# Routed down products: six matmuls of 256 columns per unit in place of two of 512 and two of 256

## The chip, the cores and the metric

One core of one Trainium2 chip runs the program. The metric is the device time of one execution in microseconds (us), the median of the runs shown. A run's time is a little longer than the span of the profiled execution, which goes from its first to its last instruction.

## The reference, cut to what matters

The tokens are x, 8 batches of 256 tokens of width 128, in fp32, with one row of 8 conditions per batch. Four layers follow one another, each added to x:

```python
x = x + cond_linear(x, cond)          # weights mixed from 8 experts, per batch
x = x + lora(x, cond)                 # base matrix and 8 rank-16 updates, per batch
x = x + moe(x, cond)                  # per batch: two chosen experts, and one shared
x = x + gated(x, cond)                # per batch: one chosen expert, 256 hidden, biases

def _gemma_mlp(x, gate_w, up_w, down_w):           # 128 -> 512 -> 128
    g = jnp.einsum('bsh,hi->bsi', x, gate_w)
    u = jnp.einsum('bsh,hi->bsi', x, up_w)
    return jnp.einsum('bsi,ih->bsh', jax.nn.gelu(g, approximate=True) * u, down_w)
```

In the third layer the two experts with the largest softmax weight are taken for each batch, their outputs are weighed and added, and the shared expert's output is added to them. The change touches the down product (`bsi,ih->bsh`) of the chosen experts.

## The kernel before

Everything is kept transposed: 128 features on the partitions, the 2048 tokens along the columns. A matmul has 128 x 128 weights and streams up to 512 columns of tokens. To hold fp32 precision with the rounded type fp32r, each operand is split into a high part (rounded) and a low part (what is left), and a product is three matmuls: high x high, high x low, low x high (`split_product`, line 300).

The first two layers are folded into one matrix per batch (`first_matrix`, `matrix`, `x2`, lines 334 to 381). The third and fourth layers are a row of *units*, and all of TensorE's work is written out by hand in the order in which it issues:

- 16 shared units (lines 513 to 526): 128 of the 512 hidden features for a pair of batches, 512 columns. Gate, up and down are three matmuls of 512 columns each.
- 32 routed units (lines 528 to 533): for batch `b = q // 4`, half `j % 2` (256 hidden features) of expert `j // 2`, with `j = q % 4`. Gate and up (`slab_up`, line 459) are two groups of six 256-column matmuls, as each has two chunks of 128 hidden features.
- 8 units of the last layer (lines 578 to 591), one per batch, with the same `slab_up`; the last of them in another order.

A unit's down product is issued three units after its gate and up (`DOWN_LAG`, line 43): after each `slab_up`, TensorE runs the down product of the third unit before. So the first three routed units are followed by shared down products, and the first three units of the last layer by routed ones.

Between them a unit goes through the other engines. ScalarE applies gelu to the gate result (`gelu`, line 626; silu in two halves in the last layer, line 689), VectorE multiplies it with the up result and the routing weight (`product`, line 926; line 1012 in the last layer), ScalarE rounds that to the high part (`round_h`, line 632) and VectorE computes the low part (`lo_h`, line 921). Both parts lie side by side in `h_pair`. For the down weights, ScalarE rounds the high part (`round_down`, line 649) and GpSimd computes the low part (`lo_down`, line 769). Gate and up weights of a unit come by a transfer on SyncE's queue (line 281), four slots deep.

The routed down product (`routed_down`, line 483) sums over the four units of a batch in one bank of `acc`; batches alternate between two banks. High and low parts of the hidden values are streamed together, 512 columns under the same high weights: the high part's result goes to the lower half of the bank and the low part's to the upper half. The low weights with the high hidden values are 256 columns for the lower half:

```python
both(0, j == 0, False)
low(0)
low(1)
both(1, False, j == 3).then_inc(down_done, 1)
```

The two halves of the bank are added to x by VectorE once per batch, after the third unit of the next batch (`add_halves`, line 942): the upper half first, then, after a semaphore of its own (`half_added`), the lower half. `round_x3` (line 950) then rounds the new x for the last layer. The down product of the last layer (`slab_down`, line 471) is two split products on one region of 256 columns, six matmuls, and is read once. The shared ones are read by `add_acc` (line 936).

Of the kernel before, what the change touches and what calls it, by code (L numbers as in the profile page):

```python
# [10 lines left out]
ALU = mybir.AluOpType  # L11
# [3 lines left out]
P = 128  # L15
B, S, D = 8, 256, 128
# [22 lines left out]
R0 = UNITS_SHARED  # L39
T0 = UNITS_SHARED + UNITS_ROUTED  # L40
W_SLOTS = 4
H_SLOTS = 4
# [27 lines left out]
def build(nc, x_first, first_in, second_in, third_in, fourth_in, x_rest, slabs_moe, slabs_l3, slabs_shared, outT):  # L70
    with ExitStack() as ctx:
        def sb(name, shape, dt=F32):
            return ctx.enter_context(nc.sbuf_tensor(name, shape, dt))
# [4 lines left out]
        def sem(name):  # L78
            return ctx.enter_context(nc.semaphore(name))
# [15 lines left out]
        x_res = sb("x_res", [P, TOKENS])  # L95
# [57 lines left out]
        dn_hi = sb("dn_hi", [P, W_SLOTS, 256], F32R)  # L153
        dn_lo = sb("dn_lo", [P, W_SLOTS, 256], F32R)
        h_act = sb("h_act", [P, 2, 512])
        place_h = sb("place_h", [P, 112])
        h_pair = sb("h_pair", [P, H_SLOTS, 2, 512], F32R)
        h_hi, h_lo = h_pair[:, :, 0, :], h_pair[:, :, 1, :]
# [18 lines left out]
        moe_hi, moe_lo = sem("moe_hi"), sem("moe_lo")  # L177
        l3_hi, l3_lo = sem("l3_hi"), sem("l3_lo")
        d_shared = [sem("d_shared0"), sem("d_shared1")]
        d_out, half_added, last_half = sem("d_out"), sem("half_added"), sem("last_half")  # L180

        dve_step, zeros_ready = sem("dve_step"), sem("zeros_ready")
        scaled_ready, bias_prod_ready = sem("scaled_ready"), sem("bias_prod_ready")
# [19 lines left out]
        down_done = sem("down_done")  # L203


        acc_read = sem("acc_read")
        wd_hi_done, wd_lo_done = sem("wd_hi_done"), sem("wd_lo_done")
# [5 lines left out]
        def acc(group, n):  # L213

            return acc_ps[:, bass.ds((group % 2) * 512, n)]
# [29 lines left out]
        def h_of(u):  # L245

            return up_ps[u % 4][:] if u < T0 else l3_up[(u - T0) % 3][:]
# [48 lines left out]
        def _(pe):  # L296
            def mm(out, lhsT, rhs, start, stop):
                return nc.tensor.matmul(out, lhsT, rhs, start=start, stop=stop)  # L298
# [128 lines left out]
            def hidden_split(u):  # L427
                pe.wait_ge(h_hi_done, u + 1)
                pe.wait_ge(h_lo_done, u + 1)

            def acc_bank_free(group):

                pe.wait_ge(acc_read, group + 1)
# [49 lines left out]
            def routed_down(q):  # L483
                b, j = q // 4, q % 4
                if j == 0:
                    acc_bank_free(PAIRS + b)
                hidden_split(R0 + q)
                pe.wait_ge(wd_hi_done, q + 1)
                pe.wait_ge(wd_lo_done, q + 1)
                slot = (R0 + q) % H_SLOTS  # L490

                def both(c, start, stop):
                    w, h = slice(c * P, (c + 1) * P), slice(c * S, (c + 1) * S)
                    return mm(acc(b, 512), dn_hi[:, q % W_SLOTS, w], h_pair[:, slot, :, h], start, stop)

                def low(c):
                    w, h = slice(c * P, (c + 1) * P), slice(c * S, (c + 1) * S)
                    mm(acc(b, S), dn_lo[:, q % W_SLOTS, w], h_hi[:, slot, h], False, False)

                both(0, j == 0, False)  # L500
                low(0)
                low(1)
                both(1, False, j == 3).then_inc(down_done, 1)


            first_x2()
            matrix(1)
# [5 lines left out]
            for u in range(1, UNITS_SHARED):  # L513
                p, c = u // 4, u % 4
# [13 lines left out]
            for q in range(UNITS_ROUTED):  # L528
                slab_up(R0 + q, q, q // 4)
                if q < DOWN_LAG:  # L530
                    shared_down(PAIRS - 1, 4 + q - DOWN_LAG)
                else:
                    routed_down(q - DOWN_LAG)
# [44 lines left out]
            for t in range(B):  # L578
                pe.wait_ge(x3_hi, t + 1)
                pe.wait_ge(x3_lo, t + 1)  # L580
                if t == B - 1:
                    last_gate_up()
                else:
                    slab_up(T0 + t, UNITS_ROUTED + t, t)
                if t < DOWN_LAG:
                    routed_down(UNITS_ROUTED + t - DOWN_LAG)
                else:
                    l3_down(t - DOWN_LAG)
# [228 lines left out]
        def _(dve):  # L817
            V = nc.vector
# [11 lines left out]
            def choose_biases():  # L830

                then(V.tensor_reduce(bias_b[:], bias_prod[:], AX_X, ALU.add))
# [88 lines left out]
            def lo_h(u):  # L921
                dve.wait_ge(h_hi_done, u + 1)
                V.tensor_tensor(h_lo[:, u % H_SLOTS, :], h_of(u),  # L923
                                h_hi[:, u % H_SLOTS, :].bitcast(F32), ALU.subtract).then_inc(h_lo_done, 1)

            def product(u, weight=None):
                k = u % 2
                dve.wait_ge(act_done, u + 1)
                dve.wait_ge(up_ready, u + 1)
                if weight is None:  # L930
                    ins = V.tensor_tensor(h_of(u), h_act[:, k, :], h_of(u), ALU.mult)  # L931
                else:
                    ins = V.scalar_tensor_tensor(h_of(u), h_act[:, k, :], weight, h_of(u), ALU.mult, ALU.mult)  # L933
                ins.then_inc(prod_done, 1)

            def add_acc(group, n, down):

                at = slice(group * n, (group + 1) * n)
                dve.wait_ge(down_done, down)
                V.tensor_tensor(x_res[:, at], acc(group, n), x_res[:, at], ALU.add).then_inc(acc_read, 1)  # L940

            def add_halves(b, down):

                at = slice(b * S, (b + 1) * S)
                dve.wait_ge(down_done, down)
                V.tensor_tensor(x_res[:, at], acc(b, 512)[:, S:2 * S], x_res[:, at], ALU.add).then_inc(half_added, 1)
                dve.wait_ge(half_added, b + 1)
                V.tensor_tensor(x_res[:, at], acc(b, S), x_res[:, at], ALU.add).then_inc(acc_read, 1)

            def round_x3(b):  # L950

                dve.wait_ge(acc_read, ACC_BIAS + PAIRS + b + 1)
                at = slice(b * S, (b + 1) * S)
                V.tensor_copy(x_hi[:, at], x_res[:, at]).then_inc(x3_hi, 1)
# [30 lines left out]
            for q in range(UNITS_ROUTED):  # L985
                b, j = q // 4, q % 4
                product(R0 + q, w_route[:, 2 * b + j // 2:2 * b + j // 2 + 1])
                lo_h(R0 + q - 1)
                if q == BIAS_DVE_Q:
                    dve.wait_ge(bias_prod_ready, 5)  # L990
                    choose_biases()
                if j == ACC_AT:
                    if b == 0:
                        add_acc(PAIRS - 1, PAIR, R0)
                    else:
                        add_halves(b - 1, R0 + 4 * b)
                if j == 3 and b > 0:
                    round_x3(b - 1)

# [6 lines left out]
            for t in range(B - 1):  # L1006
                u = T0 + t
                dve.wait_ge(up_ready, u + 1)
                for c in range(2):
                    dve.wait_ge(act_done, T0 + 2 * t + c + 1)  # L1010
                    at = slice(c * S, (c + 1) * S)
                    last = V.scalar_tensor_tensor(h_of(u)[:, at], h_of(u)[:, at], bias_b[:, 2 + c, t:t + 1],  # L1012
                                                  h_act[:, t % 2, at], ALU.add, ALU.mult)
                last.then_inc(prod_done, 1)
                lo_h(u - 1)
                if t == ACC_AT:
                    add_halves(B - 1, T0)
                if t == ACC_AT + 1:
                    round_x3(B - 1)

# [3 lines left out]
            for c in range(2):  # L1024
                dve.wait_ge(act_done, T0 + 2 * t + c + 1)
                dve.wait_ge(up_ready, u + 1 + c)
                at = slice(c * S, (c + 1) * S)
# [4 lines left out]
            for c in range(2):  # L1032
                dve.wait_ge(h_hi_done, u + 1 + c)
                h = slice(c * S, (c + 1) * S)
# [6 lines left out]
            for c in range(2):  # L1041
                h = slice(c * P, (c + 1) * P)
                at = slice(t * S + c * P, t * S + (c + 1) * P)
# [65 lines left out]
```

## Time and profile before

| what | us |
|---|---|
| median of 3 runs | 135.24 (135.14 to 135.24) |
| the profiled execution, its own time | 135.81 |
| its span, first to last instruction | 134.0 |
| TensorE busy (share of the span) | 129.9 (97%) |
| VectorE busy | 101.7 (76%) |
| ScalarE busy | 99.0 (74%) |
| GpSimd busy | 75.2 (56%) |

All times below are microseconds from the start of the span. In a timeline row the first number is the start, the second the duration; "x2" merges two instructions of the same kind that follow one another. Matmuls are pipelined: the duration of a row is longer than its distance from the next start, so the pace of TensorE is read from starts. `L298` is the line of the helper that issues every matmul, so groups are told apart by their output: `gate`, `up`, `acc`. PE is TensorE, PEld its weight loads, DVE VectorE, ACT ScalarE, POOL GpSimd, SP SyncE.

### The profile page before, as it was taken

The numbers are of one execution on the slowest core, as the hardware profiler recorded it, in microseconds if no ns is written. First come the engines' busy times: TensorE is split into PE (matmuls) and PEld (weight loads), VectorE is DVE, ScalarE is ACT, GpSimd is POOL, SyncE is SP. The second block draws the span as 40 slices with busy tenths as digits, with TensorE's granted clock in tenths as the row PEclk, the third lists the DMA queues.
The fourth block names the chain that finished last, engine by engine and source line by source line (L and its number), as shares of the span: only waits on it lengthen the run. The fifth ranks groups of instructions, "written<-read, shape, count | busy, mean of one in ns | idle before, by whom it ended". The sixth has DMA issues, their size and how long they took to land.

```text
span 134.0 us, 3164 instructions
## 1 busy us (share of the span) xinstructions
PE 129.9 (97%) x866; PEld 118.9 (89%) x866; DVE 101.7 (76%) x201; ACT 99.0 (74%) x205; POOL 75.2 (56%) x89
## 2 busy tenths in 40 slices
PE   7999999999999999999999999999999999999990
PEld 5988888888888899999999999999999999999980
DVE  0589898797775777768877687877868677898791
ACT  3774699979946478777797777766767659989860
POOL 0228449979980027468496684963452634426770
PEclk9999999999999999999999999999999999999998
DMA  4999999999005955556765657756577465665224
GB/s 151 329 395 400 415 399 402 397 403 378 19 0 213 373 202 232 237 232 247 313 257 224 248 218 313 286 220 248 220 287 312 191 273 227 259 271 203 72 87 157
DMA packets 11489, 34.54 MB, mean 258 GB/s; under 512 B 1104, under 2 KB 2512, under 8 KB 11472
## 3 DMA queue, kind: packets, MB, share of 16 engines
q1 hardware_dynamic: 11184, 34.15, 65.0%
q10 hardware_dynamic: 288, 0.20, 0.5%
q8 instruction: 7, 0.11, 0.4%
q14 instruction: 10, 0.08, 0.2%
HBM read 12.32 MB, written 1.05 MB: 100 GB/s over the span
## 4 chain that ended last, share of the span: by engine, by line
PE 90%; DVE 3%; ACT 1%; POOL 1%; issue 1%; ACTq 0%; DVEq 0%; POOLq 0%
PE up L298 31%; PE acc L298 30%; PE gate L298 29%; DVE x_res L1003 1%; DVE h_pair L923 1%; DVE up L1012 1%; POOL x_lo L779 1%; POOL x_res L805 1%; ACT h_pair L636 0%; ACTq L224 0%; ACT h_act L689 0%; DVE h_pair L1035 0%; DVE acc L1028 0%; ACT h_pair L709 0%; DVE x_res L1044 0%
## 5 line engine op out<-in xcount | busy, mean ns | idle before, releaser
L773 POOL TENSOR_TENSOR dn_lo<-slabs,dn_hi 128x256 fp32r<-128x256 f32 x40 | 29.7, 742 | 39.6 <-ACT dn_hi L654 39.5
L630 ACT ACTIVATE h_act<-gate 128x512 f32<-128x512 f32 x48 | 28.8, 600 | 23.9 <-PE gate L298 22.6
L923 DVE TENSOR_TENSOR h_pair<-up,h_pair 128x512 fp32r<-128x512 f32 x55 | 37.5, 681 | 0.0
L933 DVE SCALAR_TENSOR_TENSOR up<-h_act,w_route,up 128x512 f32<-128x512 f32 x32 | 24.1, 754 | 15.0 <-PE up L298 14.4
L298 PE MATMUL gate<-x_hi,w_gu 128*128 128x256 f32 x160 | 34.3, 278 | 0.0
L298 PE MATMUL up<-x_hi,w_gu 128*128 128x256 f32 x158 | 33.4, 276 | 0.0
L636 ACT ACTIVATE h_pair<-up 128x512 fp32r<-128x512 f32 x55 | 32.8, 597 | 0.0
L298 PEld LDWEIGHTS gate<-x_hi,w_gu 128*128 128x128 f32 x160 | 27.3, 188 | 0.2
L298 PE MATMUL acc<-h_pair,dn_hi 128*128 128x512 f32 (+1 forms) x76 | 27.2, 373 | 0.0
L298 PEld LDWEIGHTS up<-x_hi,w_gu 128*128 128x128 f32 x158 | 26.8, 188 | 0.0
L298 PE MATMUL gate<-x_lo,w_gu 128*128 128x256 f32 x80 | 22.2, 277 | 0.0
L298 PE MATMUL up<-x_lo,w_gu 128*128 128x256 f32 x79 | 21.8, 276 | 0.0
L766 POOL TENSOR_TENSOR slabs<-slabs 128x1024 fp32r<-128x1024 f32 x8 | 19.0, 2412 | 1.0 <-ACT slabs L641 1.0
L654 ACT ACTIVATE dn_hi<-slabs 128x256 fp32r x40 | 16.9, 421 | 0.1
L298 PEld LDWEIGHTS gate<-x_lo,w_gu 128*128 128x128 f32 x80 | 15.0, 188 | 1.6
L298 PEld LDWEIGHTS up<-x_lo,w_gu 128*128 128x128 f32 x79 | 14.8, 188 | 0.0
L298 PE MATMUL acc<-h_pair,dn_lo 128*128 128x256 f32 x70 | 14.4, 280 | 0.0
L298 PEld LDWEIGHTS acc<-h_pair,dn_lo 128*128 128x128 f32 x70 | 13.2, 188 | 1.2
L931 DVE TENSOR_TENSOR up<-h_act,up 128x512 f32<-128x512 f32 x16 | 11.0, 688 | 4.1 <-PE up L298 4.1
L298 PEld LDWEIGHTS acc<-h_pair,dn_hi 128*128 128x128 f32 x76 | 13.8, 188 | 0.0
L298 PE MATMUL acc<-h_pair,sh_hi 128*128 128x512 f32 x32 | 9.9, 391 | 0.0
L786 POOL TENSOR_TENSOR slabs<-slabs 128x1024 fp32r<-128x1024 f32 x4 | 9.6, 2411 | 0.0
(128 smaller groups left out, 205.1 us busy)
## 6 DMA issues: line engine op xcount, KB each, us to landing
w_gu<-slabs SPq DMA_DIRECT2D x40, 512.0 KB, 3.0
slabs<-slabs_moe SPq DMA_DIRECT2D x8, 768.0 KB, 13.1
slabs<-slabs_l SPq DMA_DIRECT2D x4, 768.0 KB, 8.5
sh_raw<-slabs_shared SPq DMA_DIRECT2D x2, 384.0 KB, 5.2
x_res<-x_rest SPq DMA_DIRECT2D x1, 768.0 KB, 6.9
outT<-x_res SPq DMA_DIRECT2D x6, 128.0 KB, 1.9
slabs<-second_in SPq DMA_DIRECT2D x1, 320.0 KB, 3.3
slabs<-third_in SPq DMA_DIRECT2D x1, 256.0 KB, 3.8
```

The costliest lines, as they stand in the source:

```text
L298: return nc.tensor.matmul(out, lhsT, rhs, start=start, stop=stop)
L630: nc.scalar.activation(h_act[:, u % 2, :], gate_ps[u % 2][:], ACT.Gelu_apprx_tanh).then_inc(act_done, 1)
L636: nc.scalar.activation(h_hi[:, u % H_SLOTS, :], h_of(u), ACT.Copy).then_inc(h_hi_done, 1)
L654: nc.scalar.activation(dn_hi[:, q % W_SLOTS, :], slab_cols(at, DOWN_AT, 256), ACT.Copy).then_inc(wd_hi_done, 1)
L766: nc.gpsimd.tensor_tensor(raw_part(2 * e, 2).bitcast(F32R), raw_part(2 * e, 2), hi_part(2 * e, 2), ALU.subtract).then_inc(moe_lo, 1)
L773: nc.gpsimd.tensor_tensor(dn_lo[:, q % W_SLOTS, :], slab_cols(at, DOWN_AT, 256), dn_hi[:, q % W_SLOTS, :].bitcast(F32), ALU.subtract).then ...
L779: nc.gpsimd.tensor_tensor(x_lo[:, at], x_res[:, at], x_hi[:, at].bitcast(F32), ALU.subtract).then_inc(x3_lo, 1)
L786: nc.gpsimd.tensor_tensor(raw_part(first, 2).bitcast(F32R), raw_part(first, 2), hi_part(first, 2), ALU.subtract).then_inc(l3_lo, 1)
L805: nc.gpsimd.tensor_tensor(x_res[:, at], out_part[:, POOL_SUMS.index(t) % 2, :], x_res[:, at], ALU.add).then_inc(summed, 1)
L923: V.tensor_tensor(h_lo[:, u % H_SLOTS, :], h_of(u), h_hi[:, u % H_SLOTS, :].bitcast(F32), ALU.subtract).then_inc(h_lo_done, 1)
L931: ins = V.tensor_tensor(h_of(u), h_act[:, k, :], h_of(u), ALU.mult)
L933: ins = V.scalar_tensor_tensor(h_of(u), h_act[:, k, :], weight, h_of(u), ALU.mult, ALU.mult)
```

## The change

The routed down product becomes a call of `slab_down`, the function that the last layer uses: for each of the two chunks of 128 hidden features the high weights with the high hidden values, the high weights with the low ones, the low weights with the high ones, each 256 columns into the same lower half of the bank. The upper half is no longer written by it. VectorE's two adds per batch become one (`add_acc`), and the semaphore between them goes.

```diff
-                hidden_split(R0 + q)
-                pe.wait_ge(wd_hi_done, q + 1)
-                pe.wait_ge(wd_lo_done, q + 1)
-                slot = (R0 + q) % H_SLOTS
-
-                def both(c, start, stop):
-                    w, h = slice(c * P, (c + 1) * P), slice(c * S, (c + 1) * S)
-                    return mm(acc(b, 512), dn_hi[:, q % W_SLOTS, w], h_pair[:, slot, :, h], start, stop)
-
-                def low(c):
-                    w, h = slice(c * P, (c + 1) * P), slice(c * S, (c + 1) * S)
-                    mm(acc(b, S), dn_lo[:, q % W_SLOTS, w], h_hi[:, slot, h], False, False)
-
-                both(0, j == 0, False)
-                low(0)
-                low(1)
-                both(1, False, j == 3).then_inc(down_done, 1)
-
+                slab_down(R0 + q, q, acc(b, S), j == 0, j == 3)
...
-            def add_halves(b, down):
-
-                at = slice(b * S, (b + 1) * S)
-                dve.wait_ge(down_done, down)
-                V.tensor_tensor(x_res[:, at], acc(b, 512)[:, S:2 * S], x_res[:, at], ALU.add).then_inc(half_added, 1)
-                dve.wait_ge(half_added, b + 1)
-                V.tensor_tensor(x_res[:, at], acc(b, S), x_res[:, at], ALU.add).then_inc(acc_read, 1)
-
...
-                        add_halves(b - 1, R0 + 4 * b)
+                        add_acc(b - 1, S, R0 + 4 * b)
...
-                    add_halves(B - 1, T0)
+                    add_acc(B - 1, S, T0)
```

## Rows read from the trace of the kernel before

**Rows 1.** Page, part 1: busy time, share of the span and instructions.

```profile
PE 129.9 (97%) x866; PEld 118.9 (89%) x866; DVE 101.7 (76%) x201; ACT 99.0 (74%) x205; POOL 75.2 (56%) x89
```

**Rows 2.** Waits of TensorE, whole span: total us, times, longest.

```profile
PE acc L298 <- PEq L1102: 0.8, 1, 0.8
```

**Rows 3.** Waits of all engines from 53 to 119.3 us: total us, times, longest.

```profile
ACT h_act L630 <- PE gate L298: 15.1, 27, 0.7
DVE up L933 <- PE up L298: 12.2, 20, 0.7
```

**Rows 4.** Windows: busy us of each engine, then granted clock, DMA share, GB/s.

```profile
16.00:28.00 12.00, 12.00 (x54) 9.97 (x53) 10.71 (x23) 10.76 (x19) 9.28 (x8) 1.00 1.03 400
28.00:44.00 16.00, 16.00 (x72) 13.23 (x71) 12.05 (x20) 12.48 (x20) 10.64 (x5) 1.00 0.49 195
44.00:47.00 3.00, 3.00 (x21) 2.73 (x20) 2.21 (x4) 1.64 (x4) 0.00 (x0) 1.00 0.94 369
47.00:53.00 6.00, 6.00 (x46) 5.60 (x45) 4.40 (x7) 4.65 (x11) 3.53 (x8) 1.00 0.48 192
53.00:68.00 15.00, 15.00 (x118) 14.39 (x117) 11.29 (x20) 11.85 (x26) 8.93 (x10) 1.00 0.62 247
68.00:83.00 15.00, 15.00 (x118) 14.38 (x117) 12.04 (x22) 12.30 (x27) 10.68 (x11) 1.00 0.69 276
...
119.00:126.00 7.00, 7.00 (x64) 7.00 (x63) 5.58 (x13) 6.54 (x18) 4.38 (x7) 1.00 0.44 170
```

**Rows 5.** Timeline of TensorE: start us, us; first routed and first last-layer down group.

```profile
53.08 0.39 PE L298 MATMUL acc<-h_pair,dn_hi 128*128 128x512 f32 x1
...
119.22 0.39 PE L298 MATMUL acc<-h_pair,dn_hi 128*128 128x256 f32 x2
```

**Rows 6.** Timeline of TensorE: ends of the two stretches with one width.

```profile
31.21 0.39 PE L298 MATMUL gate<-x_hi,sh_hi 128*128 128x512 f32 x1
...
45.49 0.28 PE L298 MATMUL gate<-x_hi,w_gu 128*128 128x256 f32 x1
...
126.02 0.28 PE L298 MATMUL gate<-x_hi,w_gu 128*128 128x256 f32 x1
```

**Rows 7.** Timeline of TensorE: one routed unit, the first matmul of each group.

```profile
59.28 0.39 PE L298 MATMUL acc<-h_pair,dn_hi 128*128 128x512 f32 x1
...
59.98 0.28 PE L298 MATMUL gate<-x_hi,w_gu 128*128 128x256 f32 x1
...
60.67 0.28 PE L298 MATMUL up<-x_hi,w_gu 128*128 128x256 f32 x1
...
61.35 0.39 PE L298 MATMUL acc<-h_pair,dn_hi 128*128 128x512 f32 x1
```

**Rows 8.** Timeline of TensorE: the units with shared down products of 512 columns.

```profile
46.90 0.63 PE L298 MATMUL acc<-h_pair,sh_hi 128*128 128x512 f32 x2
...
47.60 0.28 PE L298 MATMUL gate<-x_hi,w_gu 128*128 128x256 f32 x1
...
51.72 0.28 PE L298 MATMUL gate<-x_hi,w_gu 128*128 128x256 f32 x1
```

**Rows 9.** Instructions on the accumulator: VectorE's two adds, ns min/median/max, first and last start.

```profile
L946 DVE TENSOR_TENSOR x_res<-acc,x_res x8: 412/414/414, 60.8 to 118.7; 128x256 f32<-128x256 f32 x8
L948 DVE TENSOR_TENSOR x_res<-acc,x_res x8: 424/425/428, 61.3 to 119.2; 128x256 f32<-128x256 f32 x8
```

**Rows 10.** Timelines of ScalarE and VectorE in the last layer, with idle time before.

```profile
118.73 0.84 ACT L689 ACTIVATE h_act<-gate,bias_b 128x256 f32<-128x256 f32 x2 [0.43 <-PE gate L298]
...
120.78 0.84 ACT L689 ACTIVATE h_act<-gate,bias_b 128x256 f32<-128x256 f32 x2
...
119.53 0.88 DVE L1012 SCALAR_TENSOR_TENSOR up<-up,bias_b,h_act 128x256 f32<-128x256 f32 x2
```

**Rows 11.** Timeline of TensorE: 512-column matmuls in the shared stage.

```profile
16.00 0.40 PE L298 MATMUL gate<-x_lo,sh_hi 128*128 128x512 f32 x1
...
18.50 0.62 PE L298 MATMUL acc<-h_pair,sh_hi 128*128 128x512 f32 x2
```

More of the change, by code:

```diff
@@ L179, in build @@
         d_shared = [sem("d_shared0"), sem("d_shared1")]
-        d_out, half_added, last_half = sem("d_out"), sem("half_added"), sem("last_half")
+        d_out, last_half = sem("d_out"), sem("last_half")
         dve_step, zeros_ready = sem("dve_step"), sem("zeros_ready")
```

## The prediction

> **What bounds the kernel now.** I read the page first: TensorE is busy 97% of the span, far ahead of VectorE at 76% and ScalarE at 74% [rows 1]. A busy matmul record is no proof of a full array, so the waits come next: TensorE's whole list has one entry, 0.8 us at the start [rows 2]. In the stretch where the change acts it is the others that wait for TensorE: ScalarE's gelu for the gate matmuls 27 times, VectorE's routed product for the up matmuls 20 times [rows 3]. So the routed stage is as long as TensorE takes to stream its matmuls, and the only question there is what the stream costs per unit. The granted clock is 1.00 in every stretch read, the 2.4 GHz level [rows 4], so clock is no part of the sum.
>
> Next the pace itself, from start times. The first routed down group starts at 53.08, the first down group of the last layer (which is already six matmuls of 256 columns) at 119.22 [rows 5]. Between them lie 32 identical cycles of down, gate, up: 66.14 / 32 = **2.067 us** for 1536 + 1536 + 1536 = 4608 columns. Two other stretches stream 4608 columns with one width only. From 119.22 [rows 5] to 126.02 [rows 6] TensorE issues ten groups of six 256-column matmuls: 6.80 / 60 = 0.1133 us for one, so 18 of them, a unit, take **2.040 us**. From 31.21 to 45.49 it issues seven units of nine 512-column matmuls: 14.28 / 63 = 0.2267 us for one, again 2.040 us a unit [rows 6]. So the two widths alone run at the same rate per column, and the mix is slower than either by 0.027 us a unit. One unit shows where: the down group from 59.28 to 59.98 takes 0.70, the gate group behind it 0.69, the up group behind that 0.68 [rows 7]; the extra time lies in the group that mixes widths and in the one right behind it, and the third is back at the pure pace (6 x 0.1133 = 0.68). The three-matmul shared down products say the same: from 46.90 on, a 512-column down group stands between 256-column gate and up groups, and the two units from 47.60 to 51.72 take 2.06 each [rows 8].
>
> **The change, part by part.**
>
> *Matmuls.* Per routed unit, two of 512 and two of 256 go (1536 columns) and six of 256 come (the same 1536 columns). The columns cost nothing either way, by the two equal rates above. What can change is the 0.027 us that the mix costs. After the change, every matmul from the first routed down group to the end has 256 columns, so I take the unit at the 2.040 us that the last layer shows for exactly this form: same line, same two weights for each half, same six accumulations on one 256-column region. 32 x (2.067 - 2.040) = **0.86 us** less. The bounds: no gain, if the 0.027 has another cause (below), and 0.86 us, since the trace has no faster pace than 0.1133 for 256 columns. I take the upper value because the last layer runs the very form that comes.
>
> *Weight loads.* Each matmul has its own, so a unit has 18 in place of 16, 64 more in all. In the last layer 18 a unit run at 2.040, so I cost them at nothing; their cover is the matmul of 0.1133 in front of each. If the cover is thin under heavier transfers, that is the third rival.
>
> *Waits.* Order, lags and semaphores stay: one count of the down semaphore per unit, on the last matmul. Nothing is moved past a queue, and no transfer is added. The accumulator's upper half is left unused.
>
> *VectorE's add.* The two adds of 256 columns per batch, 0.414 and 0.425 us, eight of each, become one [rows 9], with the wait between them: about 0.42 x 8 = 3.4 us less busy time on VectorE. I cost this at nothing. In the routed stage VectorE waits for TensorE in most units [rows 3], and TensorE never for VectorE [rows 2]. What hides it is the up matmuls; were that cover gone, eight adds would be worth 3.4 us, but no wait of TensorE points there. The last of these adds stands in the last layer at 119.2, right in front of the product that starts at 119.53 with no idle time before it [rows 10], so that product may start some tenths earlier. ScalarE does not profit: it works in program order, and its next silu starts at 120.78 without idle time [rows 10]. At most 0.42 us would be saved here, at least nothing; I take nothing, since ScalarE's rows are the nearest.
>
> *The end.* Does the tail move with TensorE? At 118.73 ScalarE's silu still waited 0.43 us for the gate matmuls [rows 10]. From there ScalarE, GpSimd and VectorE run close behind one another to the end, and all of it hangs on that gate group; so the tail shifts by what TensorE gained before it, all but the last 0.02 us, which I leave in.
>
> *Sum.* The profiled execution took 135.81 us (span 134.0, 1.8 around it); less 0.86 that is 134.95. The median of the runs, 135.24, lies 0.57 below the profiled execution, so for runs I expect 135.24 - 0.86 = **134.4 us**, -0.6%.
>
> **The rivals.** What a measurement of this kernel can tell from no change is about 0.2%, 0.27 us.
>
> 1. *Only part of the loss goes.* The 0.01 us that the gate group loses [rows 7] may come from the step from the down product to the gate product, not from the widths. Then 32 x 0.01 = 0.32 us stays and 0.54 goes: 134.7. For it: the loss reaches a group whose own matmuls are all alike. Against it: in the last layer the same step costs nothing over three such groups [rows 5, 6].
>
> 2. *The loss is traffic, not width.* The mixed stretch moves weights at a DMA share of 0.62 to 0.69, the two pure stretches at 0.49 and 0.44 [rows 4]. If the transfers slow the reads of TensorE, nothing changes: 135.2. Against it: up groups in the mixed stretch keep 0.68 under that traffic [rows 7], and the shared down units lose 0.02 at a share of only 0.48 [rows 4, 8].
>
> 3. *The weight loads lose their cover* (slower). A 512-column matmul leaves room behind it in which a late load catches up; an unbroken run of 256-column ones leaves none. For it: under the heaviest traffic, share 0.94 [rows 4], the twelve matmuls from 45.49 [rows 6] to 46.90 [rows 8] take 1.41 us, 0.1175 each, while 512-column ones at a share of 1.03 [rows 4] run eleven in 2.50 us from 16.00 to 18.50, 0.227 each [rows 11], their usual pace. At 0.1175 a unit is 18 x 0.1175 = 2.115, 0.048 over now: 32 x 0.048 = 1.5 us more, 136.8. It decides once a 256-column matmul takes over 2.067 / 18 = 0.1148. Against it: the up groups under 0.62 to 0.69 stand at 0.68 / 6 = 0.1133 [rows 7].
>
> 4. *A fixed part per matmul* (slower). At 2.4 GHz 256 columns are 0.1067 us; the pace is 0.1133, 6.7 ns over. Were those a fixed part of each matmul, two more per unit would cost 32 x 2 x 6.7 ns = 0.43 us: 135.7. Against it: 512 columns take 0.2267, 13.3 ns over their 0.2133, twice as much, so the surplus goes by columns. The Trainium skill (TensorE: Matmul & The Clock Gate, section "Back-to-back issue gap") speaks against the change in this way: a warm matmul takes N / 2.4 plus a fixed 2.5 ns or so. By it the change would be an estimated 64 x 2.5 ns = 0.16 us slower, 135.4. The trace does not agree here: twice 0.1133 equals 0.2267, with no fixed part left over.
>
> That the change does not do what it says I see no room for: the new call is the last layer's own function, and the single add reads the region that it writes.
>
> **How the numbers follow.** The forecast gets 0.64, as three stretches agree on it and it is the form seen. Rival 1 gets 0.16, rival 2 0.11, rival 3 0.05, rival 4 0.04. Faster by over 0.2%: 0.64 + 0.16 = 0.80; within 0.2%: 0.11; slower: 0.09. The range runs from 134.1 (the forecast less the spread of the runs, 0.1, and half of what VectorE's last add could give) to 135.3 (no gain, rival 2, plus the spread); it leaves out the two slow rivals, 0.09.
>
> **What the profile after would show.** Right: 32 cycles from the first routed down group to the first of the last layer in 65.3 us, 0.1133 per matmul in all three groups, TensorE's list of waits as empty as before; eight adds fewer on VectorE and more idle time there before the routed product; the tail the same, 0.86 us earlier. Rival 1 shows as down groups of 0.68 and gate groups still at 0.69; rival 2 as 2.067 with matmuls all alike; rival 3 as gate and up groups that grow too, most where the DMA share is highest; rival 4 as an even 2.08 a unit. The forecast would be wrong altogether if a wait of TensorE appeared, on the down product's weights or on the hidden values, since a faster TensorE leaves ScalarE and GpSimd 0.027 us less per unit.

## The result, and the profile after

The change is faster: 134.61 us as the median of 17 runs (134.07 to 135.56) against 135.30 of 17 runs of the kernel before (134.91 to 135.87); ratio 0.9953, 95% interval 0.9934 to 0.9973. The profiled execution took 134.94 us with a span of 133.1, where before it was 135.81 and 134.0.

The page's first part, in the form of [rows 1]; the matmuls rise from 866 to 930, as 32 x 2 should:

```profile
PE 128.1 (96%) x930; PEld 119.5 (90%) x930; DVE 99.2 (75%) x193; ACT 99.1 (74%) x205; POOL 75.2 (57%) x89
```

The timeline of TensorE (start, duration), first the ends of the 32 cycles, as in [rows 5], with one unit between them, as in [rows 7]:

```profile
53.06 0.39 PE L298 MATMUL acc<-h_pair,dn_hi 128*128 128x256 f32 x2
...
59.19 0.39 PE L298 MATMUL acc<-h_pair,dn_hi 128*128 128x256 f32 x2
...
59.87 0.28 PE L298 MATMUL gate<-x_hi,w_gu 128*128 128x256 f32 x1
...
60.55 0.28 PE L298 MATMUL up<-x_hi,w_gu 128*128 128x256 f32 x1
...
61.23 0.39 PE L298 MATMUL acc<-h_pair,dn_hi 128*128 128x256 f32 x2
...
118.34 0.39 PE L298 MATMUL acc<-h_pair,dn_hi 128*128 128x256 f32 x2
```

The 32 cycles take 118.34 - 53.06 = 65.28 us where they took 66.14: 2.040 us a unit, and in the unit shown down, gate and up take 0.68 each. That is 0.86 us, and it is the whole difference of the two profiled executions (135.81 - 134.94 = 0.87): what stands ahead of 53 takes as long (53.08 then, 53.06 now), and so does what stands behind (134.0 - 119.22 = 14.78 then, 133.1 - 118.34 = 14.76 now).

TensorE's list of waits (total us, times, longest) has one entry more than in [rows 2]:

```profile
PE up L298 <- DMA slabs<-third_in: 0.9, 1, 0.9
PE acc L298 <- PEq L1077: 0.8, 1, 0.8
```

The new one ends at 6.32, on an input transfer; from there to the end TensorE has no wait. The profiled execution of the kernel before was about as late at that place, without a wait on record: the `gate` products behind it begin at 6.97 there, at 6.87 here, and at 6.28 in the run with one add below. So the two executions start the routed stage together by chance.

The windows (busy time of each engine, then granted clock, DMA share, GB/s) show that the traffic in the stretch is as it was in [rows 4]:

```profile
53.00:68.00 15.00, 15.00 (x135) 15.00 (x134) 11.12 (x19) 12.05 (x27) 9.10 (x10) 1.00 0.62 250
68.00:83.00 15.00, 15.00 (x135) 15.00 (x134) 11.54 (x20) 12.11 (x26) 10.81 (x12) 1.00 0.70 277
```

The same 15 us now hold 135 matmuls in place of 118 (those cut by an edge counted); clock and DMA share are all but unchanged.

In the last layer, the timelines of ScalarE and VectorE, to be read beside [rows 10]:

```profile
117.86 0.84 ACT L672 ACTIVATE h_act<-gate,bias_b 128x256 f32<-128x256 f32 x2 [0.40 <-PE gate L298]
...
119.91 0.84 ACT L672 ACTIVATE h_act<-gate,bias_b 128x256 f32<-128x256 f32 x2
```

```profile
117.90 0.41 DVE L923 TENSOR_TENSOR x_res<-acc,x_res 128x256 f32<-128x256 f32 x1
118.55 0.88 DVE L987 SCALAR_TENSOR_TENSOR up<-up,bias_b,h_act 128x256 f32<-128x256 f32 x2 [0.24 <-PE up L298]
```

VectorE's product used to start with no idle time behind the two adds; now it waits 0.24 us for TensorE's up matmuls. The add that went was turned into idle time, and ScalarE's next silu starts without idle time as before.

### The profile page after: what moved, and what is told of

It is laid out like the page before. It is cut to its first block, busy times and chain, and to the rows that moved or that the text cites. A ratio compares the mean times of both kernels' runs of the same rounds, so it can differ in the third digit from the quotient of the medians.

```text
span 133.1 us, 3284 instructions
## 1 busy us (share of the span) xinstructions
PE 128.1 (96%) x930; PEld 119.5 (90%) x930; DVE 99.2 (75%) x193; ACT 99.1 (74%) x205; POOL 75.2 (57%) x89
## 4 chain that ended last, share of the span: by engine, by line
PE 85%; DMA 3%; DVE 3%; ACT 1%; POOL 1%; issue 1%; SPq 1%; ACTq 0%; DVEq 0%; POOLq 0%
PE gate L298 29%; PE up L298 29%; PE acc L298 28%; DMA slabs<-third_in 3%; DVE x_res L978 1%; DVE h_pair L906 1%; DVE up L987 1%; POOL x_lo L762 1%; POOL x_res L788 1%; ACT h_pair L619 0%; ACTq L224 0%; ACT h_act L672 0%; DVE h_pair L1010 0%; SPq L258 0%; DVE acc L1003 0%
## 5 line engine op out<-in xcount | busy, mean ns | idle before, releaser
L298 PE MATMUL acc<-h_pair,dn_hi 128*128 128x256 f32 x140 | 25.5, 276 | 0.0
L298 PEld LDWEIGHTS acc<-h_pair,dn_hi 128*128 128x128 f32 x140 | 21.1, 188 | 0.0
L298 PE MATMUL acc<-h_pair,dn_lo 128*128 128x256 f32 x70 | 19.3, 276 | 0.0
L298 PEld LDWEIGHTS up<-x_lo,w_gu 128*128 128x128 f32 x79 | 14.8, 188 | 0.0
```

## The experiments

Times are medians with the ratio to the kernel before on the same chip. "A unit" is one cycle of down, gate and up, read as above from the first routed down group to the first of the last layer, divided by 32.

**One add, nothing else.**

```diff
-    V.tensor_tensor(x_res[:, at], acc(b, 512)[:, S:2 * S], x_res[:, at], ALU.add).then_inc(half_added, 1)
-    dve.wait_ge(half_added, b + 1)
     V.tensor_tensor(x_res[:, at], acc(b, S), x_res[:, at], ALU.add).then_inc(acc_read, 1)
```

> The kernel before without VectorE's add of the upper half and without the wait behind it; it leaves out the part of the down product from the low part of the hidden values. My theory: VectorE's add is off the path; unit 2.067, TensorE with no wait as before, ratio 1.000 within 0.2%. Rival (the add that went is part of the gain): up to 0.4 us less where the last add stood on the path to the end, ratio 0.997; 0.86 us less, ratio 0.9936, if it was all of it.

Measured: 135.11, ratio 0.9989 (0.9971 to 1.0007); the unit 2.067 (52.37 to 118.50) and the tail 14.8 us (133.3 - 118.50), both as before. VectorE's add is worth nothing that can be measured.

**The two wide matmuls side by side.** The last count moves with them to `low(1)`.

```diff
...
                 both(0, j == 0, False)
-                low(0)
-                low(1)
-                both(1, False, j == 3).then_inc(down_done, 1)
+                both(1, False, False)
+                low(0)
+                low(1).then_inc(down_done, 1)
```

> The kernel before with its two 512-column matmuls put side by side ahead of the two of 256, so that the unit has one wide stretch in place of two. My theory (the loss comes with a change of width): between half of the loss (unit 2.053) and the 0.02 that the shared down group loses with its one wide stretch (unit 2.060), so 0.2 to 0.45 us less than before, ratio 0.9967 to 0.9985. Rival (the loss goes by the number of wide matmuls): unit 2.067, ratio 1.000. Rival (the loss goes by the reading of hidden values in two pieces): the same, 2.067.

Measured: 134.90, ratio 0.9968 (0.9951 to 0.9986); the unit 2.053 (52.53 to 118.24). The same four matmuls in another order lose half as much. So neither the number of wide matmuls nor their reading in two pieces sets the loss; it goes by how the widths follow one another.

**Narrow matmuls amid wide ones**, in the shared stage of the kernel after.

```diff
+                if 0 < u < UNITS_SHARED - DOWN_LAG and c > 0:
+                    for t in range(2):
+                        at = slice(t * S, (t + 1) * S)
+                        last = split_product(acc(p, 512)[:, at], sh_hi[:, w], sh_lo[:, w], h_hi[:, c, at],
+                                             h_lo[:, c, at], False, c == 3 and t == 1)
+                    last.then_inc(down_done, 1)
+                    return
```

> The kernel after, with 9 of the shared down products (three wide matmuls each, amid wide gate and up groups) as six matmuls of 256 columns, the same columns. My theory (a change of width costs, in either direction): each of the 9 units 0.02 to 0.027 us longer, 2.06 to 2.067 in place of 2.040, so 0.18 to 0.24 us over the kernel after, ratio to before about 0.995 where the kernel after has 0.9936 by its trace. Rival (narrow matmuls are the cheaper form): the 9 units at 2.040 or below, time as the kernel after or less. Rival (a fixed part per matmul): 0.0067 us for each of 27 more matmuls, the same 0.18 us, but even over the unit and not in the groups at a change of width.

Measured: 134.89, ratio 0.9964 (0.9946 to 0.9981). The times can't tell it from the kernel after; the timeline of TensorE can:

```profile
29.85 0.40 PE L298 MATMUL acc<-h_pair,sh_hi 128*128 128x256 f32 x2
...
30.56 0.40 PE L298 MATMUL gate<-x_hi,sh_hi 128*128 128x512 f32 x1
...
31.26 0.40 PE L298 MATMUL up<-x_hi,sh_hi 128*128 128x512 f32 x1
...
31.95 0.40 PE L298 MATMUL acc<-h_pair,sh_hi 128*128 128x256 f32 x2
```

The unit takes 0.71 + 0.70 + 0.69 = 2.10, not the 2.06 expected: mixing costs in this direction too, and more. A fixed part per matmul would show in the down group alone; here gate and up lose as well. From the gate of the fourth shared unit (16.35) to the first routed one (45.17) it took 28.82 us, against 17.12 to 45.47 = 28.35 in the kernel after, 0.47 more over nine units, 0.05 each. Narrow matmuls are not cheaper as such.

**Narrow matmuls, both halves and two adds kept.** Here `narrow(c, stop)` is `both(c, ...)` cut into two matmuls of 256 columns, one for each half.

```diff
...
-                both(0, j == 0, False)
+                if j == 0:
+                    both(0, True, False)
+                else:
+                    narrow(0, False)
                 low(0)
                 low(1)
-                both(1, False, j == 3).then_inc(down_done, 1)
+                narrow(1, j == 3).then_inc(down_done, 1)
```

> The kernel before with its wide routed down matmuls cut in two, both halves of the accumulator and VectorE's two adds kept. Only the first matmul of each batch stays 512 columns wide, since it opens the accumulator for both halves: 8 wide ones are left of 64. My theory (one width in the stream is what gains): units without a wide matmul at 2.040 us, the eight with one at about 2.053, so 0.86 - 8 x 0.013 = 0.75 us less than before, ratio about 0.9944. Rival (the gain came from the add that went, or from the half of the accumulator that is no longer written): units stay at 2.067, time as before, ratio 1.000.

Measured: 137.41, ratio 1.0144 (1.0115 to 1.0173), 2 us *slower*, which neither theory had. TensorE has no wait but the 0.8 us at the start, the granted clock is 1.00 in the stretch, and the unit takes 2.120 (52.59 to 120.42). The timeline shows where it begins:

```profile
51.91 0.28 PE L298 MATMUL up<-x_hi,w_gu 128*128 128x256 f32 x1
...
52.59 0.39 PE L298 MATMUL acc<-h_pair,dn_hi 128*128 128x512 f32 x1
52.81 0.40 PE L298 MATMUL acc<-h_pair,dn_lo 128*128 128x256 f32 x2
53.05 0.40 PE L298 MATMUL acc<-h_pair,dn_hi 128*128 128x256 f32 x2
53.28 0.28 PE L298 MATMUL gate<-x_hi,w_gu 128*128 128x256 f32 x1
...
53.99 0.28 PE L298 MATMUL up<-x_hi,w_gu 128*128 128x256 f32 x1
...
120.42 0.40 PE L298 MATMUL acc<-h_pair,dn_hi 128*128 128x256 f32 x2
```

The up group ahead of the first routed down product runs at 0.68 / 6 = 0.1133 per matmul. Behind the single wide matmul at 52.59 the gate group takes 0.71 and the up group no less, 0.1178 per matmul (2.120 / 18), and so it stays to the end, through the last layer too: the same code, instruction for instruction, that ran at 0.1133 before.

**The shared tail narrow too.**

```diff
+                if u > UNITS_SHARED - 1 - DOWN_LAG:
+                    for t in range(2):
+                        at = slice(t * S, (t + 1) * S)
+                        last = split_product(acc(p, 512)[:, at], sh_hi[:, w], sh_lo[:, w], h_hi[:, c, at],
+                                             h_lo[:, c, at], c == 0 and t == 0, c == 3 and t == 1)
+                    last.then_inc(down_done, 1)
+                    return
```

> The kernel after, with the last three shared down products, which stand amid the 256-column groups of the first routed units, as six matmuls of 256 columns too. My theory: the two units from 47.6 on go from 2.06 to 2.040 and the first by as much, 0.06 us less than the kernel after, 0.92 less than before, ratio about 0.993; the 0.06 is seen in the trace alone. Rival (the shared down products lose their time by something else, such as the change of stage): those units stay at 2.06.

Measured: 137.39, ratio 1.0163 (1.0119 to 1.0207), the unit 2.120 (52.48 to 120.32). From the first routed gate (44.67) on there is no wide matmul in the stream, and the first twelve narrow ones run at 0.1178 as they do in every kernel here (1.41 us from 45.49 to 46.90 before). This time the pace never recovers.

**What a weight load takes.** The routed down products cut into matmuls of 128 columns:

```diff
...
+                        for t in range(2):
+                            out = acc(b, S)[:, t * P:(t + 1) * P]
+                            at = slice(c * S + t * P, c * S + (t + 1) * P)
+                            last = mm(out, wt, part[:, slot, at], False, j == 3 and c == 1 and k == 2 and t == 1)
...
```

> The kernel after with its routed down products cut once more, into matmuls of 128 columns (the first of each batch stays 256): 12 per unit, 11 in the first unit of a batch, the same columns. It measures what a weight load takes where its matmul no longer covers it. If the pace of 0.1133 us goes by columns alone (my theory): 0.057 per matmul, unit 2.040, time as the kernel after. Rival (the pace of the 256-column matmuls is already set by the weight loads, one per 0.1133): the down group takes 12 x 0.1133 = 1.36 in place of 0.68, 32 x 0.68 - 8 x 0.11 = some 21 us more than the kernel after.

Measured: 155.17, ratio 1.145 (1.140 to 1.150). The timeline of one unit:

```profile
54.91 0.56 PE L298 MATMUL acc<-h_pair,dn_hi 128*128 128x128 f32 x4
55.31 0.39 PE L298 MATMUL acc<-h_pair,dn_lo 128*128 128x128 f32 x2
55.53 0.61 PE L298 MATMUL acc<-h_pair,dn_hi 128*128 128x128 f32 x4
55.98 0.39 PE L298 MATMUL acc<-h_pair,dn_lo 128*128 128x128 f32 x2
56.20 0.33 PE L298 MATMUL gate<-x_hi,w_gu 128*128 128x256 f32 x1
56.37 0.28 PE L298 MATMUL gate<-x_lo,w_gu 128*128 128x256 f32 x1
```

Twelve matmuls of 128 columns take 56.20 - 54.91 = 1.29 us, almost what twelve of 256 would take. The first four take 0.40, with one short step among them; the eight behind, from 55.31 to 56.20, take 0.89, 0.111 each, where their columns alone would be 0.057. Their weight loads start at even steps:

```profile
54.80 0.53 PEld L298 LDWEIGHTS acc<-h_pair,dn_hi 128*128 128x128 f32 x4
...
55.47 0.53 PEld L298 LDWEIGHTS acc<-h_pair,dn_hi 128*128 128x128 f32 x4
...
56.14 0.19 PEld L298 LDWEIGHTS gate<-x_hi,w_gu 128*128 128x128 f32 x1
```

Twelve of them take 56.14 - 54.80 = 1.34 us, 0.112 each. So here the load is the pace: 0.111 to 0.112 us for 128 x 128 weights. A 256-column matmul of 0.1133 covers its successor's load with some 0.002 us to spare. The Trainium skill (TensorE: Matmul & The Clock Gate, section "LDWEIGHTS (loading the stationary operand)") puts a load at the columns of the weights divided by 1.2 GHz, an estimated 0.107 us for 128. This trace shows a little more, and the measurement decides.

**A wide group lifts the pace.** The shared tail narrow as above, but its last product, three matmuls, wide:

```diff
-                if u > UNITS_SHARED - 1 - DOWN_LAG:
+                if UNITS_SHARED - 1 - DOWN_LAG < u < UNITS_SHARED - 1:
```

> The kernel with the shared tail narrow, in which TensorE kept to 0.1178 us per matmul from the first routed unit to the end, but with its last shared down product wide again: three matmuls of 512 columns ahead of the routed products. Theory (an unbroken run of 256-column matmuls holds one of two paces, 0.1133 or 0.1178, and wide matmuls lift it to the faster): 2.12 us per unit before that group, 2.040 behind it to the end, time as the kernel after within 0.2 us, 134.7, ratio to before 0.995. Rival (the narrow shared products broke something that lasts, such as the use of the two halves of the bank): 2.12 stays, 137.4, ratio 1.016.

```profile
49.61 0.28 PE L298 MATMUL up<-x_hi,w_gu 128*128 128x256 f32 x1
...
50.32 0.63 PE L298 MATMUL acc<-h_pair,sh_hi 128*128 128x512 f32 x2
50.79 0.39 PE L298 MATMUL acc<-h_pair,sh_lo 128*128 128x512 f32 x1
51.02 0.28 PE L298 MATMUL gate<-x_hi,w_gu 128*128 128x256 f32 x1
...
51.70 0.28 PE L298 MATMUL up<-x_hi,w_gu 128*128 128x256 f32 x1
...
52.38 0.39 PE L298 MATMUL acc<-h_pair,dn_hi 128*128 128x256 f32 x2
...
117.66 0.39 PE L298 MATMUL acc<-h_pair,dn_hi 128*128 128x256 f32 x2
```

Ahead of the wide group the up group takes 0.71, behind it gate and up take 0.68, and the 32 units 65.28 us, 2.040 each. The three wide matmuls alone turn 2.12 into 2.040 for the rest of the program. Measured: 134.96, ratio 0.9989 (0.9964 to 1.0015), where the kernel without them had 1.0163; the runs can't tell it from the kernel before, of which more below. The transfers are much the same in both, as the windows of one stretch show, first without the wide group, then with it:

```profile
53.00:68.00 15.00, 15.00 (x129) 15.00 (x129) 10.65 (x18) 11.44 (x26) 9.25 (x10) 1.00 0.61 241
53.00:68.00 15.00, 15.00 (x134) 15.00 (x134) 11.24 (x19) 12.02 (x26) 9.80 (x10) 1.00 0.64 257
```

At the same clock and a DMA share of 0.61 and 0.64, TensorE gets through 129 and 134 matmuls: neither clock nor traffic chooses the pace here.

**One wide matmul doesn't lift it.** Of that last product only the first matmul is wide:

```diff
+                    if u == UNITS_SHARED - 1:
+                        mm(acc(p, 512), sh_hi[:, w], h_hi[:, c, :], False, False)
...
```

> The same kernel with a single wide matmul, the first of the last shared down product, and 256 columns in the rest of it. If any wide matmul lifts the pace: 2.040 behind it, 134.7, ratio 0.995. If one alone, with narrow ones right behind it, doesn't lift (as the single wide one at the head of each batch didn't in the run with narrow matmuls and two adds): 2.12 stays, 137.4, ratio 1.015.

Measured: 137.68, ratio 1.0166 (1.0128 to 1.0204), the unit 2.120 (53.11 to 120.95). One, here with four narrow ones of the same product behind it, is not enough.

**One wide matmul drops it.** The kernel after, with one more wide matmul ahead of the down product of q = 16:

```diff
+                if q == 16:
+                    hidden_split(R0 + q)
+                    pe.wait_ge(wd_hi_done, q + 1)
+                    mm(acc(b, 512), dn_hi[:, q % W_SLOTS, 0:P], h_hi[:, (R0 + q) % H_SLOTS, :], True, True)
                 slab_down(R0 + q, q, acc(b, S), j == 0, j == 3)
```

> The kernel after with one 512-column matmul more, whose result is overwritten, ahead of the first routed down product of the fifth batch, half way through the narrow run. Does one wide matmul amid narrow ones drop the pace? If not: its own 0.227 us and a change of width, about 0.24 us over the kernel after, units 2.040 on both sides, ratio to before 0.9965. If so: 2.12 from there for the 16 routed units and those of the last layer that are left, 0.24 + 20 x 0.08 = 1.8 us over the kernel after, 136.4, ratio 1.008.

Measured: 136.05, ratio 1.0072 (1.0046 to 1.0099). The timeline of TensorE (the row at 85.02 merges the wide matmul with the two narrow ones behind it):

```profile
83.66 0.28 PE L298 MATMUL gate<-x_hi,w_gu 128*128 128x256 f32 x1
...
84.34 0.28 PE L298 MATMUL up<-x_hi,w_gu 128*128 128x256 f32 x1
...
85.02 0.62 PE L298 MATMUL acc<-h_pair,dn_hi 128*128 128x512 f32 x3
...
85.95 0.28 PE L298 MATMUL gate<-x_hi,w_gu 128*128 128x256 f32 x1
...
86.66 0.28 PE L298 MATMUL up<-x_hi,w_gu 128*128 128x256 f32 x1
87.36 0.40 PE L298 MATMUL acc<-h_pair,dn_hi 128*128 128x256 f32 x2
...
119.16 0.40 PE L298 MATMUL acc<-h_pair,dn_hi 128*128 128x256 f32 x2
```

Gate and up take 0.68 and 0.68 ahead of it, 0.71 and 0.70 behind it, and it stays so: the 32 cycles, from 52.38 to 119.16, take 66.79 us in place of 65.28. Of the 1.51 more the wide matmul's own columns are 0.23; the rest, over a microsecond, is what it does to those behind it.

**A wide pair per batch, both halves and two adds.** As the run with narrow matmuls and two adds, but with `both(0)` and `both(1)` side by side in the first unit of each batch.

> The run with narrow matmuls and VectorE's two adds, with two wide matmuls side by side in the first unit of each batch in place of one; the other three units of a batch stay narrow and write both halves. Theory of the two paces: the wide pair lifts the pace once per batch, three units at 2.040 and one at about 2.053 (as with the wide ones together), 32 x 0.027 - 8 x 0.013 = 0.76 us less than before, ratio 0.9944; the two adds cost nothing. Rival (writing the two halves in turn drops the pace by itself): the units behind the pair back at 2.12, 1.0 to 2.0 us more than before, ratio 1.007 to 1.015. Rival (the add that went was the gain): 2.067.

The profiled execution shows 2.043 a unit (53.09 to 118.48): narrow matmuls into both halves with two adds run at the fast pace. The 2 us of the earlier run were the pace, not the halves and not the adds. The runs were 135.42 (134.21 to 137.07), ratio 0.9995 (0.9968 to 1.0022). Their spans, median 133.0 against 133.4 of before in the same comparison, are shorter; the time outside the span was 2.3 us in the median where all other kernels here have 1.8 to 1.95. Where that comes from was not tried.

**The kernel after once more, and a wide pair per batch into one half.** The second has the pair as above and `slab_down` for the other three units.

> The kernel after once more, on another chip. If its narrow run held the faster pace in every execution, the runs would spread as those of before do (0.96 us over 17 runs) and the largest would lie 0.86 below the largest of before; the 17 runs so far spread 1.49 us, and their largest, 135.56, lies only 0.31 below. Theory (in some executions the pace drops to 0.1178 part of the way): the same wide spread again, some runs over 135.1, and a trace that shows the pace at 0.1133 to the end or a point from which it is 0.1178. Rival (the spread is that of the start alone): at most 1.0 us from lowest to highest and nothing over 135.1.

> Two wide matmuls side by side in the first unit of each batch, as in the run with the wide pair, but the other three units are the narrow ones of the kernel after, into one half of the bank; VectorE's two adds stay. Its trace: 24 units at 2.040 and 8 at 2.053, 0.75 us less than before. If drops of the pace are what widens the spread and the pair lifts it again once per batch: no run over 135.3, spread 1.0 us or less, median 134.7, as low as that of the kernel after or lower. If the pair can also drop the pace, or the drops come from elsewhere: spread as wide as with the pair before (134.21 to 137.07).

The kernel after: 134.84 (134.23 to 135.49), ratio 0.9960 (0.9939 to 0.9980), and its trace holds 2.040 throughout (53.03 to 118.31). Its runs spread over 1.26 us and two lie over 135.1, as the theory of drops had it. What the traces show could make up such a spread without a drop: the first routed gate begins between 44.64 and 45.49 from profile to profile, and the stretch from the first last-layer down group to the end takes 14.8 us or, in the runs with the wide last group and with the pair into one half, 15.4 (133.1 - 117.66; the issue of ScalarE's last transfer takes 0.94 or 0.96 there in place of 0.34). Together that is 1.5 us, as much as the spread of the 17 runs. Neither trace of the kernel after has a drop or the longer end, so the theory is not borne out; for the runs without a trace it is not excluded.

The pair into one half: 135.06 (134.54 to 137.17), ratio 0.9977 (0.9962 to 0.9993), 2.043 in its trace. It is not better than the kernel after. In this and in the pair before, one run of twelve took 137.17 or 137.07 us; there is no trace of either, so why is open.

## Why the prediction was right, and where it was not

*The sum.* 32 x 0.027 = 0.86 us was the forecast; the two profiled executions, which begin the routed stage at the same time, differ by 0.87. That they begin together is chance, so the match to 0.01 is partly luck; the 65.28 us of the 32 cycles are not, as the repeat has them too. In runs the gain was 0.69 us and, the second time, 0.44 us (135.28 to 134.84). A gain of 0.86 would be a ratio of 0.9936: the first interval, 0.9934 to 0.9973, just holds it, the second, 0.9939 to 0.9980, does not. Beginning and end of the program vary by up to 1.5 us between traces, and whether the missing 0.2 to 0.4 comes from there is open.

*Where the loss was.* Right: in the mix of widths. Down, gate and up groups are all at 0.68 now; half the changes of width cost half (2.053), mixing elsewhere costs there (2.10). But an unmixed run is not fast by itself, as the runs at 2.12 show.

*The rivals.* Part of the loss staying in the gate group: no, 0.68. Traffic: no, 2.040 at DMA shares of 0.62 and 0.70. A fixed part per matmul: no, the unit would be 2.08. The Trainium skill's 2.5 ns per matmul (TensorE: Matmul & The Clock Gate, section "Back-to-back issue gap"), which the page gives for an isolated matmul and by which the change would be an estimated 0.16 us slower, doesn't show in this trace either.

*The weight loads.* This is the step that failed, though the time came out. The prediction took the pace of the last layer as a property of the form ("same line, same two weights for each half") and cost the loads at nothing. In four experiments that same last layer, in the same form, ran at 2.12: an unbroken narrow run has two paces, 0.1133 and 0.1178, and nothing in the prediction chose between them. The change got the faster one because the last three shared down products, left wide, happen to stand right ahead of the narrow run and lift its pace; with them narrow the same change is 1.6% slower. As far as the prediction's reasons go, that part is luck. The third rival had the slower pace and its price nearly right (0.1175 and 136.8; measured 0.1178 and 137.4), but named the wrong trigger: not heavy transfers but what stands ahead in TensorE's stream. Whether the thin cover of the loads, some 0.002 us, is what makes the slower pace possible is not shown.

*The add, the waits, the tail.* Right: no time from the add alone (ratio 0.9989), no wait of TensorE in the routed stage or behind it, the tail 0.86 us earlier and equally long.

## What to carry to other kernels

Read the pace of a matmul stream from start to start, by group, and compare stretches with the same columns: a loss of 1% between matmuls shows there, while TensorE reads as busy throughout. A pace seen elsewhere in the program is evidence only if what stands ahead of it in the stream is the same too; where every matmul has a weight load of nearly its own length, look how the run is entered, and check that one pace holds to the end. Don't finish a cleaning-up (here: the last three wide products) because the first part paid; that step alone turned 0.5% faster into 1.6% slower.

## What the runs showed that was not expected

An unbroken run of 256-column matmuls, each with its own weight load of 0.111 to 0.112 us, runs at 0.1133 or at 0.1178 us per matmul, at the same granted clock (1.00), without a wait in the trace, and keeps its pace for 65 us and more. Seen from these traces: it begins slow behind the long wide shared stage; a group of three wide matmuls lifts it; a pair of them, repeated, leaves it fast; a single one dropped it in two experiments, and in two failed to lift it.

The kernel before mixes both in each unit, as these rows of its trace show (the unit of [rows 7]):

```profile
59.28 0.39 PE L298 MATMUL acc<-h_pair,dn_hi 128*128 128x512 f32 x1
59.51 0.40 PE L298 MATMUL acc<-h_pair,dn_lo 128*128 128x256 f32 x2
59.74 0.39 PE L298 MATMUL acc<-h_pair,dn_hi 128*128 128x512 f32 x1
59.98 0.28 PE L298 MATMUL gate<-x_hi,w_gu 128*128 128x256 f32 x1
```

In the mean of the 32 units the two narrow ones behind its first wide matmul take 0.236 us, twice the 0.1178 of the slow pace; its second wide one takes 0.233 in place of 0.227; and the gate group behind it takes 0.691 in place of 0.680, its first steps slow and the last at 0.1133. The three together are 0.009 + 0.007 + 0.011, its 0.027 us. So here the pace recovers behind a single wide matmul: how many wide ones stand together is not the whole rule. What in TensorE holds the pace between matmuls these runs don't show.
